# V of the image tokens from the staged patches and a centred folded matrix, in an early-fusion transformer layer

**Profiler page.** One profiled execution on the slowest core, in us unless ns is written; L12 is line 12 of the kernel. 1 busy time (PEld: TensorE's weight loads), 2 busy tenths in 40 slices (PEclk: granted clock), 3 DMA queues, 4 the chain that ended last, 5 costly groups with the idle time before them and its releaser, 6 DMA issues.

```text
span 1143.9 us, 21876 instructions
## 1 busy us (share of the span) xinstructions
PE 1105.8 (97%) x8106; PEld 1095.2 (96%) x8106; DVE 891.0 (78%) x2269; ACT 540.9 (47%) x1130; POOL 468.8 (41%) x794
## 2 busy tenths in 40 slices
PE   6689999999999999999999999899999999999998
PEld 5689999999999999999999998799999999999997
DVE  5867777777777777877777654788888898888885
ACT  3233334333333433334333333666766766766752
POOL 4324333334333334443334233553544453454541
PEclk9799999999999999999999998999999999999999
DMA  5000000000000000000000000503030312303000
GB/s 165 1 1 1 1 1 2 1 1 1 1 1 1 1 1 1 1 1 1 1 1 1 1 1 10 166 29 98 27 109 19 105 62 63 109 29 96 29 27 27
DMA packets 39420, 34.29 MB, mean 30 GB/s; under 512 B 12484, under 2 KB 35220, under 8 KB 39316
## 3 DMA queue, kind: packets, MB, share of 16 engines
q1 hardware_dynamic: 39315, 32.91, 9.3%
HBM read 23.88 MB, written 9.02 MB: 29 GB/s over the span
## 4 chain that ended last, share of the span: by engine, by line
PE 91%; DVE 4%; DMA 2%; POOL 1%; SPq 1%; issue 1%; ACT 0%; DVEq 0%; ACTq 0%; POOLq 0%
PE ps L1184 43%; PE ps L1253 20%; PE ps L1426 17%; PE ps L1123 8%; DMA posb<-in_L_tok_pos 1%; PE ps L1190 1%; DVE h_lo L1002 1%; PE ps L1191 1%; DMA w_raw<-in_L_ffn_W 1%; POOL w_hi L551 1%; DVE w_lo L979 0%; PE ps L1272 0%; DVE xn L817 0%; SPq L364 0%; POOL x2s L538 0%
## 5 line engine op out<-in xcount | busy, mean ns | idle before, releaser
L1253 PE MATMUL ps<-V_hi,PT_hi 128*128 128x256 f32 (+3 forms) x648 | 183.7, 284 | 0.0
L1253 PE MATMUL ps<-V_hi,PT_lo 128*128 128x256 f32 (+3 forms) x648 | 183.6, 283 | 0.0
L1253 PE MATMUL ps<-V_lo,PT_hi 128*128 128x256 f32 (+3 forms) x648 | 183.5, 283 | 0.0
L604 ACT ACTIVATE probs<-ps,smax 128x1101 f32<-128x1101 f32 (+1 forms) x72 | 85.0, 1180 | 189.3 <-DVE smax L869 189.3
L1426 PE MATMUL ps<-w_hi,h_hi 128*128 128x256 f32 (+1 forms) x576 | 166.2, 288 | 1.5 <-DVE h_lo L1002 1.2
L1426 PE MATMUL ps<-w_hi,h_lo 128*128 128x256 f32 (+1 forms) x576 | 161.6, 281 | 0.0
L1426 PE MATMUL ps<-w_lo,h_hi 128*128 128x256 f32 (+1 forms) x576 | 161.2, 280 | 0.0
L706 ACT ACTIVATE gel<-ps,b_sb 128x384 f32<-128x384 f32 (+1 forms) x192 | 106.5, 555 | 101.6 <-PE ps L1184 84.6
L1184 PE MATMUL ps<-xT_hi,G_hi 128*128 128x368 f32 (+1 forms) x432 | 149.0, 345 | 1.3 <-DVE G_lo L854 1.3
L1002 DVE TENSOR_TENSOR h_lo<-gel,h_hi 128x384 fp32r<-128x384 f32 (+1 forms) x192 | 123.2, 685 | 27.5 <-ACT h_hi L709 27.4
L1184 PE MATMUL ps<-xT_lo,G_hi 128*128 128x368 f32 (+1 forms) x432 | 142.9, 331 | 0.0
(11 more groups left out here) (191 smaller groups left out, 2881.4 us busy)
## 6 DMA issues: line engine op xcount, KB each, us to landing
w_raw<-in_L_ffn_W SPq DMA_DIRECT2D x31, 512.0 KB, 5.4
out<-yb SPq DMA_DIRECT2D x64, 128.0 KB, 1.7
b_raw<-in_L_ffn_b SPq DMA_DIRECT2D x16, 128.0 KB, 6.3
img<-in_x SPq DMA_DIRECT2D x2, 784.0 KB, 5.3
posb<-in_L_tok_pos SPq DMA_DIRECT2D x1, 1024.0 KB, 10.3
Z<-in_txt SPq DMA_DIRECT2D x1, 616.0 KB
out<-yb SPq DMA_DIRECT2D x8, 77.0 KB
w_raw<-in_L_ffn_W SPq DMA_DIRECT2D x2, 256.0 KB, 2.8
```

What stands on the lines that cost most here:

```text
L604: act.activation(probs[0:r, 0:S].rearrange("p (a b) -> p a b", b=SW), scores[0:r], ACT.Exp, bias=smax[0:r, j, 2:3], scale=SCALE, accum_out ...
L1253: m = pe.matmul(ps[0:r, OB, 0:D], PT[0:kr, kt, 0:r], v_at(V, b, kt, kr), start=(n == 0), stop=(n == 3 * NT - 1))
```

**Old kernel.**

| | before |
|---|---|
| median of 3 runs | 1147.81 us (1146.97 to 1150.44) |
| the profiled execution | 1145.92 us, span 1143.9 us |
| TensorE busy | 1105.8 us, 97% of the span |
| VectorE busy | 891.0 us, 78% |
| ScalarE busy | 540.9 us, 47% |
| GpSimd busy | 468.8 us, 41% |

**Task.**

```python
patches = x.reshape(B, n, p, n, p).transpose(0, 1, 3, 2, 4).reshape(B, n * n, p * p)
h = jnp.einsum('bnd,ed->bne', patches, W) + b + pos
h = jnp.concatenate([h, txt], axis=1)
# attention on layernorm(h), which subtracts the mean of a row and divides by its deviation
q = src @ Wq.T + bq
k = src @ Wk.T + bk
v = src @ Wv.T + bv
row_mask = (q[:, :, 0] != 0) & (k[:, :, 0] != 0)
scores = jnp.einsum('bid,bjd->bij', q, k) * scale
prob = softmax(where(mask, scores, -1e9)); prob = where(mask, prob, 0)
out = jnp.einsum('bij,bjd->bid', prob, v) @ Wo.T + bo
h = h + out
# then h + ffn(layernorm(h)), top 2 of 8 experts per image, and a last layer norm inside
```

**Patch.** V of an image token is rstd x (h - mean(h)) x M + bias, with M the folded value matrix. With M centred (the mean over its rows taken away from each column) the mean of h drops out, and h is patches x W plus position and bias, so h x M is patches x (W x M) plus a constant of each position. The change computes `wvs` = W x M (98 rows, the patch is there as a high and a low half) and `VP` = (position + bias) x M once, in the prologue. For images 1 to 7 and their eight image tiles, V comes from two matmuls with the patches as the stationary side (`pst`, a copy that ScalarE makes of each group's patches before the tokens overwrite them); VectorE adds `VP`, and in one more operation scales by rstd and adds the bias. Text tiles and image 0 go the old way. `acc` has two slots instead of eight, and the sum over an image's tokens is taken on TensorE inside the next image's first group, no longer all together at the end.

```diff
...
         ph = ExitStack()
-        acc = sb("acc", [P, NB, D], F32, ph)
+        acc = sb("acc", [P, 2, D], F32, ph)
         xT_hi = sb("xT_hi", [P, 2, DH, SE], F32R, ph)
...
         c_row = sb("c_row", [P, 2 * NT], F32, ph)
+        VP = sb("VP", [P, NIT, VW], F32, ph)
+        pst = sb("pst", [KD, CW], F32R, ph)
+        wvs_hi = sb("wvs_hi", [KD, VW], F32R, ph)
+        wvs_lo = sb("wvs_lo", [KD, VW], F32R, ph)
         ph.close()
...
+        def from_patches(b, c, j):
+            return b > 0 and c * TC + j < NIT
+
+        def posT_at(T, n=1):
+            t = (1 + T // 4) * NT + T % 4
+            return Z[:, t:t + n, :].rearrange("p t d -> p (t d)")
+
+        cm = Z[:, 3 * NT:3 * NT + 2, :].rearrange("p t d -> p (t d)")[:, 0:VW]
+
+        def sum_col(h, b):
+            return ps[:, 1, 400 + h * NB + b:401 + h * NB + b]
+
         def w2_at(W, b, k):
...
             pool.memset(mv1[:], 0.0).then_inc(c_zero, 1)
-            pool.memset(acc[:], 0.0).then_inc(c_zero, 1)
             for X in (xT_hi, xT_lo):
...
                 wait_apart(pool, nmr2_done, t + 1)
+                a = acc[0:r, b % 2, :]
+                if c == 0 and j == 0:
+                    if b > 1:
+                        pool.wait_ge(sum_done, b - 1)
+                    pool.tensor_scalar(a, z_at(t, r), rs, nm, ALU.mult, ALU.add).then_inc(acc_done, 1)
+                    return
                 pool.tensor_scalar(x2t[0:r, :], z_at(t, r), rs, nm, ALU.mult, ALU.add).then_inc(x2_done, 1)
-                wait_apart(pool, x2_done, t + 1)
-                a = acc[0:r, bass.ds(b, 1), :].rearrange("p o d -> p (o d)")
+                wait_apart(pool, x2_done, t - b)
+                wait_apart(pool, acc_done, t)
                 pool.tensor_tensor(a, a, x2t[0:r, :], ALU.add).then_inc(acc_done, 1)
...
-            pool.wait_ge(c_zero, 9)
+            pool.wait_ge(c_zero, 8)
             pool.wait_ge(ld_rows, 16 * 3)
             pool.tensor_scalar(br_row[:], br_row[:], -1.0, None, ALU.mult).then_inc(br_neg, 1)
-            for c in range(NC):
+            ln1_and_bo(0, 0)
+            pool.wait_ge(cm_copied, 1)
+            pool.wait_ge(su_done, 1)
+            pool.tensor_tensor(fold[:], fold[:], cm.unsqueeze(1).to_broadcast([P, DH, VW]), ALU.add).then_inc(centred, 1)
+            for c in range(1, NC):
                 ln1_and_bo(0, c)
...
+            def stage(b, c):
+                n = min(TC, NIT - c * TC) * P
+                act.wait_ge(v_ready, b * NT + c * TC)
+                act.activation(pst[:, 0:n], patches(b, c * CW, n), ACT.Copy).then_inc(staged, 1)
+
+            def copy_posT(s, bank):
+                act.wait_ge(vp_turned, s + 1)
+                act.activation(posT_at(2 * s, 2), ps[:, bank, :], ACT.Copy).then_inc(vp_copied, 1)
+
+            def copy_VP(s, banks):
+                act.wait_ge(vp_ready, s + 1)
+                act.activation(VP[:, 2 * s:2 * s + 2, :], ps[:, banks[0]:banks[1] + 1, 0:VW], ACT.Copy).then_inc(vp_done, 1)
+
             def split_g(b, c):
...
             act.wait_ge(su_done, 1)
+            act.wait_ge(cm_ready, 1)
+            act.activation(cm, ps[:, 0, 0:VW], ACT.Copy, scale=-1.0 / D).then_inc(cm_copied, 1)
+            copy_posT(0, 1)
+            copy_posT(1, 2)
             for c in range(NC):
...
                     split_v(0, c, j)
+                if c:
+                    copy_VP(c - 1, (AUX, OB))
+            copy_posT(2, OB)
+            copy_posT(3, T0)
             split_g(0, 0)
-            act.wait_ge(c_zero, 9)
+            act.wait_ge(c_zero, 8)
             act.wait_ge(pt_even, NPG // 2)
...
             exp_tile(0, 0, 0)
+            copy_VP(2, (AUX, OB))
+            copy_VP(3, (T1, T2))
...
                                        ps[:, TB[u], 0:CW], ACT.Copy).then_inc(t_hi, 1)
+                    if j == 0 and has_next:
+                        stage(b + 1, c)
                     if j == 1:
...
                     if T < NIT:
+                        if b:
+                            dve.wait_ge(staged, (b - 1) * NC + c + 1)
                         dve.wait_ge(h_ready, b * NIT + T + 1)
...
                 dve.wait_ge(v_ready, t + 1)
-                dve.tensor_tensor(vf[0:r, j % 2, :], ps[0:r, bank, 0:VW], v_bias[0:r, :], ALU.add).then_inc(v_f, 1)
+                if from_patches(b, c, j):
+                    dve.wait_ge(vp_done, NIT // 2)
+                    dve.tensor_tensor(vf[0:r, j % 2, :], ps[0:r, bank, 0:VW], VP[0:r, c * TC + j, :], ALU.add
+                                      ).then_inc(v_sum, 1)
+                    dve.wait_ge(v_sum, (b - 1) * NIT + c * TC + j + 1)
+                    dve.scalar_tensor_tensor(out=vf[0:r, j % 2, :], in0=vf[0:r, j % 2, :], scalar=rs1[0:r, j:j + 1],
+                                             in1=v_bias[0:r, :], op0=ALU.mult, op1=ALU.add).then_inc(v_f, 1)
+                else:
+                    dve.tensor_tensor(vf[0:r, j % 2, :], ps[0:r, bank, 0:VW], v_bias[0:r, :], ALU.add).then_inc(v_f, 1)
...
                 qz = q_zero[0:r, j % 2:j % 2 + 1]
+                i = (b % 2) * NT + c * TC + j
                 dve.tensor_scalar(qz, vf[0:r, j % 2, D:D + 1], 0.0, None, ALU.not_equal).then_inc(v_info, 1)
-                dve.tensor_copy(row_at(c_row, b, c, j, r), vf[0:r, j % 2, D + 2:D + 3]).then_inc(v_info, 1)
+                dve.tensor_copy(c_row[0:r, i:i + 1], vf[0:r, j % 2, D + 2:D + 3]).then_inc(v_info, 1)
                 dve.wait_ge(v_hi, t + 1)
...
             low_g(0, 0)
+            dve.wait_ge(ws_ready, 1)
+            dve.tensor_copy(wvs_hi[:], ps[0:KD, T1, 0:VW]).then_inc(ws_hi, 1)
+            dve.wait_ge(ws_hi, 1)
+            dve.tensor_tensor(wvs_lo[:], ps[0:KD, T1, 0:VW], wvs_hi[:].bitcast(F32), ALU.subtract).then_inc(ws_done, 1)
             shift(0, 0, 0)
...
             dve.wait_ge(r_pe, 1)
-            rlink(dve.tensor_scalar(meanT[:], ps[:, 0:DH, 0:NB], -1.0 / S, None, ALU.mult))
+            rlink(dve.tensor_scalar(meanT[:], ps[:, 1, 400:400 + DH * NB].rearrange("p (h n) -> p h n", h=DH), -1.0 / S, None, ALU.mult))
             dve.wait_ge(r_pe, 2)
...
                 r = nrows(c, j)
+                if from_patches(b, c, j):
+                    pe.wait_ge(staged, (b - 1) * NC + c + 1)
+                    pe.wait_ge(ws_done, 1)
+                    p = pst[:, j * P:(j + 1) * P]
+                    pe.matmul(ps[:, bank, 0:VW], p, wvs_hi[:], start=True, stop=False)
+                    pe.matmul(ps[:, bank, 0:VW], p, wvs_lo[:], start=False, stop=True).then_inc(v_ready, 1)
+                    return
                 pe.wait_ge(xt_lo, b * NT + c * TC + j + 1)
...
                 for h in range(DH):
-                    m = pe.matmul(ps[:, h, b:b + 1], acc[:, b, h * P:(h + 1) * P], ones[:, 0:1],
+                    m = pe.matmul(sum_col(h, b), acc[:, b % 2, h * P:(h + 1) * P], ones[:, 0:1],
                                   start=True, stop=True)
-                return m
+                m.then_inc(sum_done, 1)
+
+            def turn_pos(s, bank):
+                for T in (2 * s, 2 * s + 1):
+                    for h in range(DH):
+                        k = (T % 2) * DH + h
+                        m = turn(ps[:, bank, k * P:(k + 1) * P], posb[:, T, h * P:(h + 1) * P], P)
+                m.then_inc(vp_turned, 1)
+
+            def pos_values(s, banks):
+                pe.wait_ge(vp_copied, s + 1)
+                for T, bank in zip((2 * s, 2 * s + 1), banks):
+                    for h in range(DH):
+                        m = pe.matmul(ps[:, bank, 0:VW], posT_at(T)[:, h * P:(h + 1) * P], fold[:, h, :],
+                                      start=(h == 0), stop=(h == DH - 1))
+                m.then_inc(vp_ready, 1)
...
                 embed(0, T, T % 8)
+            pe.wait_ge(h_done, 1)
+            for h in range(DH):
+                m = pe.matmul(ps[:, 0, 0:VW], ones[:], fold[:, h, :], start=(h == 0), stop=(h == DH - 1))
+            m.then_inc(cm_ready, 1)
+            pe.wait_ge(h_done, 2)
+            pe.wait_ge(posb_done, 1)
+            turn_pos(0, 1)
+            pe.wait_ge(h_done, 3)
+            turn_pos(1, 2)
             pe.wait_ge(h_done, NIT)
...
                 if c:
+                    pe.wait_ge(centred, 1)
+                    if c == 2:
+                        pe.wait_ge(vp_done, 1)
+                    pos_values(c - 1, (AUX, OB))
                     pe.wait_ge(v_f, c * TC)
+                else:
+                    pe.wait_ge(cm_copied, 1)
+                    pe.wait_ge(vp_copied, 2)
                 for j, bank in enumerate(SB):
                     values(0, c, j, bank)
+            pe.wait_ge(vp_done, 2)
+            turn_pos(2, OB)
+            turn_pos(3, T0)
+            for h in range(DH):
+                m = pe.matmul(ps[0:KD, T1, 0:VW], wt_sb[:, h].rearrange("p a k -> p (a k)"), fold[:, h, :],
+                              start=(h == 0), stop=(h == DH - 1))
+            m.then_inc(ws_ready, 1)
             pe.wait_ge(v_f, NT)
...
```

(31 more changed lines are left out.)

**Predicted.** The prediction took TensorE to bound the attention stage, busy 120.00 of 120 us. From 1147.8 us it took 24 us kept in the loop and added 7.5 us of prologue: 1131 us, range 1124 to 1141.

**Outcome.** Change in run time: -1.5%.

| | before | after |
|---|---|---|
| median | 1147.39 us (1143.91 to 1150.44, 4 runs) | 1129.78 us (1128.73 to 1130.84, 4 runs) |
| ratio | | 0.9847, 95% interval 0.9817 to 0.9878 |
| the profiled execution | 1145.92 us, span 1143.9 us | 1130.84 us, span 1129.3 us |
| TensorE busy | 1105.8 us, 97% | 1096.2 us, 97% |
| VectorE busy | 891.0 us, 78% | 915.3 us, 81% |

A forecast was written before the change was run, and what follows sets the result against it.

The forecast's parts named there:

- A matmul's price: TensorE, V of 56 image tiles: 0.119 us for each matmul removed, 0.48 us a tile, 26.6 us in all.
- What the loop kept: Attention loop: 24 us of the 26.6 us gain stay, some 10% being lost to late PT_lo and row maxima.
- late `PT_lo`: Attention loop: together with late row maxima, it was expected to lose some 10% of the gain.
- both come within a microsecond of each other: A pass over three tiles: TensorE shrinks by 1.4 us, VectorE grows by about 0.7 us, leaving them nearly equal.
- VectorE's wait for `V_hi`: VectorE, each pass: the new operations of tiles 1 and 2 fall into its waits, 0.85 us of them for V_hi.
- they only move: Token sums: they change place only; the forecast sum gives them no gain or cost.
- The prologue: Before the loop, a chain of latencies: centring add, position products, copy, turns, patch matrix and two copies add about 7.5 us.
- the centring add: Prologue, GpSimd ahead of the second rstd: two 256-column adds, 1.5 us.
- the two copies behind the first exponentials: Prologue, behind the first exponentials: two copies add about 1.3 us.
- The position products: Prologue, in front of V of the second and third group: they add about 2 us.
- worst case: VectorE limits every pass, added operations paid in full: loop gives 4 us, prologue costs 9, 1153 us; slower 0.05.

**Why the prediction came out right, and where two of its terms did not.**

**The main cause.** V of 56 image tiles takes two matmuls instead of six, and TensorE is the limit of the attention stage. When each of these tiles was given its four matmuls back, with all else as changed, the kernel took 1152.1 us, 1.0055 of the kernel before, where the changed kernel's 1129.8 us are 0.9847 of it.

**A matmul's price.** The prediction took 0.119 us for one, from a chain of nine of nearly the same width, and so 26.6 us for 224. The traces show 0.12 us from start to start, before and after, and no change from 128 to 98 rows. The Trainium skill, "TensorE: Matmul & The Clock Gate", section "Wait — 56ns, not 53.3ns?", gives the column count over 2.4 GHz plus about 2.5 ns, which for 260 columns makes an estimate of 0.111 us; the trace has 0.12, and the measurement decides. The record's own 0.28 us would have promised 63 us.

**What the loop kept.** The prediction kept 24 us of 26.6 and got 20.6: the stretch from the first turned probabilities to the last attention matmul fell from 640.3 to 619.7 us. The prediction named late `PT_lo` (the low part of the turned probabilities, which VectorE writes) as the loss, which was right, but sized it at about 2.6 us; TensorE's waits are 4.9 us around the V products of a group's second and third tile and 1.0 us in the turned probabilities, which wait for the additions that free their banks. 26.6 less these is 20.7. Against the changed kernel with every V from the turned rows and six matmuls again, where the stretch is 640.0 us, 20.3 are measured, and the moved token sums give 0.3 more.

The step that failed is the one that let only VectorE's sum of work count ("both come within a microsecond of each other"). The lateness comes over the program order. ScalarE makes the high part of a group's first V tile, which waits for VectorE's addition and now also for the scaling (2.72 us, where it was 2.17 before), ahead of three ready `PT_hi` (the high part of the turned probabilities); VectorE makes that tile's low part ahead of `PT_lo`, which waits for `PT_hi`; and TensorE waits for `PT_lo`. Before the change the same order stood there, and TensorE, with more matmuls to do, reached these products late enough not to wait: with its four matmuls given back to each tile, the waits there came to 0.7 us. Putting the V parts behind `PT_hi` and `PT_lo` on both engines, with no operation less, took 1126.2 us against 1130.5 us beside it, and the 4.9 us were gone. Leaving out the scaling and the bias, the stretch fell to 613.8 us, 26.2 us below 640.0: all of the 26.6 but 0.4. Moving the low part on VectorE alone, behind the row maximum, took the 4.9 us down to 2.5, but the kernel took 1133.9 us, 0.9906 of the kernel before where the changed kernel has 0.9847, since the additions behind it came later and held back the next turned probabilities. With ScalarE's order alone changed no kernel was run. That the operations of the second and third tile fall into VectorE's wait for `V_hi` was right for the image tiles: before the change it waited 0.85 us there, and its timeline after has no wait before that `V_lo`.

**The token sums.** That they only move was right in sum: 640.0 us against 640.3 us from the first turned probabilities to the last attention matmul, with only the prologue and the sums changed. The two sides were not foreseen, and that they cancel is luck. Inside the loop each sum costs 0.45 us, 3.1 us in all (28 records of one column). In the old place they took 3.1 us as well, of which 1.3 us filled a wait for `PT_lo`, so they cost 1.8 us; behind them the granted clock was 0.59 for four microseconds, and the attention products stood 0.21 us apart instead of 0.12, which cost 1.6 us more. In the loop the granted clock stayed at 1.00 from 75 to 690 us of the span.

**The prologue.** Predicted 7.5 us, 6.0 in the one pair of profiles, and 3.9 us (1.9 to 5.8) by the timed runs of a kernel with only the prologue and the moved sums, whose loop was as long as before. The parts were named rightly: the centring add took 1.26 us of GpSimd on the chain (1.5 predicted), the two copies behind the first exponentials 1.00 us (1.3 predicted). The position products were taken as 2 us in front of V of the second and third group; on the chain of waits stood one set of them, with 3.0 us where the granted clock was 0.63 and 2.0 us where it was 1.00. The start of the loop varied between 68.6 and 72.4 us in seven profiles with this prologue (65.0 in the one before), so the term was too high, by how much stays open.

**The sum.** The prediction was 1131 us, and 1129.8 us was measured. That is closer than its terms, and in part luck, as two misses cancel: the loop gave 3.4 us less than forecast, and the prologue took 1.5 us less by the pair of profiles and 3.6 us less by the timed runs. Its worst case, an added VectorE operation paid in full so that the loop gives back only 4 us, did not come: with six matmuls a tile in place the added VectorE operations lengthened the same stretch only from 640.0 to 641.0 us.

**What to carry to other kernels.**

Price a matmul that is taken away by the distance between starts on the bounding engine, not by its record, and then look at what the shorter stretch used to hide. When an operation is added to a chain between two engines, follow it into the program order of a third: an instruction that waits for it may stand ahead of ready work that the bounding engine needs. Before calling an engine full, swap the order; here it gave back 4.35 us with all the work left in. And ask what a block of work was covering before taking it away: the wait on ScalarE was there before the change.

**What the runs showed of the hardware.**

An engine that shows 120.00 busy of 120 us can still wait: of 4.9 us of waits in the attention stage of the changed kernel all but 0.4 us show only as starts a tenth of a microsecond or so further apart, as 0.20 instead of 0.12 us, because records of 0.28 us overlap. The same prologue code ended within a band of 3.9 us in seven profiles, and eight records of position products took 3.02 us where the granted clock over them was 0.63 and 1.99 us where it was 1.00, so the first ran partly at 1.2 and partly at 2.4 GHz. In the kernel before, 28 records of one column in a row took 3.1 us and were followed by a granted clock of 0.59 over four microseconds, in the one profile of that kernel; the same work, four records at a time between wide matmuls, left it at 1.00 and cost 0.45 us each time. Why the clock fell is not shown.
